# Router weights for the second half of chunk 0 by broadcast transfers, with earlier gathers and a ring of products in reused places

### Which function is being tuned?

```python
topk_idx, topk_w = _router(x, gate_w, e_bias)
combine = zeros((T, N_EXPERTS)).at[arange(T)[:, None], topk_idx].add(topk_w)
h = relu2(einsum('th,eih->tei', x, up_w))
h = h * combine[:, :, None]
moe_out = einsum('tei,ehi->th', h, down_w)
shared = relu2(x @ shared_up_w.T) @ shared_down_w.T
return moe_out + shared            # then a residual and a layer norm
```

### Which lines change?

Blocks 8 to 15 of chunk 0 (g = 10 to 17) now take their weights from transfers too, so the spread matmul is left for g = 2 to 9 alone. There are two gathers: chunk 0's stands right behind the turning of the weights, chunk 1's in step g = 3 (it was in step 5). ACT copies the rows out in steps 2 and 4 (it was step 7). SP writes both sets of rows to DRAM, and only then issues the broadcasts, four for chunk 0 and eight for chunk 1, of 512 KB each as before. The four for chunk 0 go into a new buffer, `weights_wide0`; the room comes from the five products `hid`, which get places in `up_raw`, `squares` and `x2_own_tok` that nobody reads any more.

```diff
@@ -81,7 +81,7 @@
         m["wp"] = sb("wp_centered", [P, P])
         bank = [ctx.enter_context(nc.psum_tensor(f"bank{k}", [P, CH], F32)) for k in range(8)]
 
-        m["rows"] = nc.dram_tensor("combine_rows", [NE, CH], F32, kind="Internal").ap()
+        m["rows"] = nc.dram_tensor("combine_rows", [ONTOK // CH, NE, CH], F32, kind="Internal").ap()
         first_layer(nc, t, m, bank)
         second_layer(nc, t, m, bank, out)
 
@@ -935,7 +935,10 @@
         LEAD, LAG = 24, 3
         TURN = 4
         NH = LEAD + 3
-        r, h = ([sb(f"{n}{k}", [P, CH]) for k in range(NR)] for n in ("relu", "hid"))
+        flat = lambda ap: ap.rearrange("p a b -> p (a b)")
+        r = [sb(f"relu{k}", [P, CH]) for k in range(NR)]
+        h = [flat(m["up_raw"][:, 3 * TT:4 * TT, :])] + [flat(m["sq"][:, a:a + TT, :]) for a in (SQ["Wd"], SQ["Wq"])] + [
+            flat(m["tok"][:, :, :])[:, c * CH:(c + 1) * CH] for c in range(OCH)]
         h2 = [sb(f"relu_sq{k}", [P, CH]) for k in range(NH)]
         oT = [m["x2T"][:, c * CH:(c + 1) * CH] for c in range(OCH)]
         x4 = [m["up_raw"][:, TT * c:TT * (c + 1), :] for c in range(OCH)]
@@ -945,10 +948,13 @@
 
 
         GROUP = 4
-        by_dma = lambda g: BLOCKS[g][0] == OCH - 1
-        cr = m["up_raw"][0:NE, 2 * TT:3 * TT, :].rearrange("p a b -> p (a b)")
-        rows_mm, rows_out, rows_in = sem("rows_mm"), sem("rows_copied"), sem("rows_in_dram")
-        wide_in = [sem(f"weights_wide_in{n}") for n in range(NRB // GROUP)]
+        FROM = (NRB // 2, 0)
+        by_dma = lambda g: BLOCKS[g][1] >= FROM[BLOCKS[g][0]]
+        cw0 = sb("weights_wide0", [P, NRB - FROM[0], CH])
+        wides = (cw0, cw)
+        cr = [flat(m["up_raw"][0:NE, a:a + TT, :]) for a in (0, 2 * TT)]
+        rows_mm, rows_out, rows_in = sem("rows_mm"), sem("rows_copied"), [sem(f"rows_in_dram{c}") for c in range(OCH)]
+        wide_in = [[sem(f"weights_wide_in{c}_{n}") for n in range((NRB - FROM[c]) // GROUP)] for c in range(OCH)]
 
         power_set = sem("power3_set")
         sums_mm, raw_mm, dv, pw = sem("bn_sums_mm"), sem("raw_qk_mm"), sem("bn_step"), sem("bn_rstd")
@@ -996,7 +1002,6 @@
             ahead = lambda s: s + LEAD - min(LEAD - LEAST, max(0, s - TAPER + SLOW) // SLOW)
             return range(max(0, ahead(g - 1) + 1), min(ahead(g) + 1, NB2))
 
-        GATHER = SB + 3
 
         def squared(eng, g):
 
@@ -1024,14 +1029,17 @@
 
         @block.sync
         def _(e):
-            e.wait_ge(rows_out, 1)
-            e.dma_start(m["rows"], cr[:, :]).then_inc(rows_in, 16)
-            e.wait_ge(rows_in, 16)
-            for n in range(NRB // GROUP):
-                rows = m["rows"][2 * n * GROUP:2 * (n + 1) * GROUP, :].rearrange("(j x) t -> x j t", x=2)
-                for x in range(2):
-                    e.dma_start(cw[x * INTER:(x + 1) * INTER, n * GROUP:(n + 1) * GROUP, :],
-                                rows[x:x + 1].broadcast_to([INTER, GROUP, CH])).then_inc(wide_in[n], 16)
+            for c in range(OCH):
+                e.wait_ge(rows_out, c + 1)
+                e.dma_start(m["rows"][c], cr[c][:, :]).then_inc(rows_in[c], 16)
+            for c in range(OCH):
+                e.wait_ge(rows_in[c], 16)
+                for n in range((NRB - FROM[c]) // GROUP):
+                    first = 2 * (FROM[c] + n * GROUP)
+                    rows = m["rows"][c, first:first + 2 * GROUP, :].rearrange("(j x) t -> x j t", x=2)
+                    for x in range(2):
+                        e.dma_start(wides[c][x * INTER:(x + 1) * INTER, n * GROUP:(n + 1) * GROUP, :],
+                                    rows[x:x + 1].broadcast_to([INTER, GROUP, CH])).then_inc(wide_in[c][n], 16)
             for n in range(NHALF):
                 c, _, ts = half(n)
                 e.wait_ge(normed4[c], HT * (n % 2 + 1))
@@ -1116,6 +1124,7 @@
             def gather(c):
 
                 e.wait_ge(R.c_out, c + 1)
+                need(e, rows_out, c)
                 first_unit = sel[:, :, :].rearrange("p j (x u) -> p (j x) u", u=INTER)[:, :, 0]
                 e.matmul(O[1][0:NE, :], first_unit, R.cT[:, c * CH:(c + 1) * CH], start=True, stop=True).then_inc(rows_mm, 1)
 
@@ -1160,12 +1169,13 @@
                     for b in range(SB):
                         down(b)
                     R.turn(e, CT)
+                    gather(0)
                 for b in ups(g):
                     up(b)
                 if 0 <= g < NB2:
                     spread(g)
-                if g == GATHER:
-                    gather(OCH - 1)
+                if g == SB + 1:
+                    gather(1)
                 if SB + LAG <= g < NB2 - SB + LAG:
                     down(g - LAG)
                     if g - LAG == NB + TURN:
@@ -1223,9 +1233,10 @@
                 if g == SB:
                     for c in range(OCH):
                         R.copy(e, CT, c)
-                if g == GATHER + 2:
-                    e.wait_ge(rows_mm, 1)
-                    e.activation(cr[:, :], O[1][0:NE, :], ACT.Copy).then_inc(rows_out, 1)
+                if g in (SB, SB + 2):
+                    c = int(g > SB)
+                    e.wait_ge(rows_mm, c + 1)
+                    e.activation(cr[c][:, :], O[1][0:NE, :], ACT.Copy).then_inc(rows_out, 1)
                 for b in ups(g):
                     relu(b)
                 for b in ups(g - 1):
@@ -1362,8 +1373,9 @@
                 if routed(g):
                     i = routed_before(g)
                     if by_dma(g):
-                        e.wait_ge(wide_in[BLOCKS[g][1] // GROUP], 32)
-                        wk = cw[:, BLOCKS[g][1], :]
+                        c, j = BLOCKS[g]
+                        e.wait_ge(wide_in[c][(j - FROM[c]) // GROUP], 32)
+                        wk = wides[c][:, j - FROM[c], :]
                     else:
                         e.wait_ge(c_mm, i + 1)
                         wk = C[i % 2][:, :]
```

### Where does the old version spend its time?

One profiled execution on the slowest core, in us unless ns is written; L12 is line 12 of the kernel. 1 busy time (PEld: TensorE's weight loads), 2 busy tenths in 40 slices (PEclk: granted clock), 3 DMA queues, 4 the chain that ended last, 5 costly groups with the idle time before them and its releaser, 6 DMA issues. The chain is left out here.

```text
span 218.9 us, 3947 instructions; the slowest of 8 cores (213.8 to 218.9 us)
## 1 busy us (share of the span) xinstructions
PE 199.4 (91%) x1182; PEld 147.2 (67%) x1182; DVE 163.0 (74%) x451; ACT 143.4 (66%) x431; POOL 118.3 (54%) x151
## 2 busy tenths in 40 slices
PE   7379999996999999999999978999999899999990
PEld 6146677985879988898977755958887454554450
DVE  2467649999998899999989935256999535588925
ACT  3245689996969998899986568447999522322200
POOL 7450144499956899777775335442999411130402
PEclk9955699999699999999999999979999999999997
DMA  5999771400140002300000000000000029994011
GB/s 124 298 322 231 232 254 46 102 5 1 38 99 14 1 0 60 88 0 3 0 1 0 3 1 1 0 3 0 1 0 0 3 58 200 216 214 92 4 44 49
DMA packets 8741, 15.38 MB, mean 70 GB/s; under 512 B 1707, under 2 KB 5520, under 8 KB 8080
## 3 DMA queue, kind: packets, MB, share of 16 engines
q1 hardware_dynamic: 8210, 14.62, 25.5%
q0 software_dynamic: 112, 0.39, 1.1%
q10 hardware_dynamic: 398, 0.12, 0.3%
HBM read 12.58 MB, written 0.59 MB: 60 GB/s over the span
## 5 line engine op out<-in xcount | busy, mean ns | idle before, releaser
L1263 POOL TENSOR_TENSOR relu_sq<-relu 128x512 f32<-128x512 f32 x23 | 24.6, 1088 | 23.6 <-ACT relu L1214 23.5
L1214 ACT ACTIVATE relu<-bank 128x512 f32<-128x512 f32 x36 | 20.6, 597 | 16.7 <-PE bank L1113 16.4
L1133 PE MATMUL bank<-hid,dn 128*128 128x512 f32 x64 | 30.2, 594 | 0.0
L381 PE MATMUL bank<-squares,k_sq 128*128 128x128 f32 x128 | 18.0, 284 | 3.7 <-DVE k_sq L639 3.5
L489 ACT ACTIVATE square_unused<-bank 128x128 bf16<-128x128 f32 x64 | 17.1, 303 | 5.0 <-PE bank L330 3.6
L497 ACT ACTIVATE x_tok<-bank,rstd 128x128 f32<-128x128 f32 x64 | 18.2, 368 | 3.2 <-issue 2.4
L752 POOL TENSOR_SCALAR var_eps<-square_sum 128x4 f32<-128x4 f32 x16 | 3.1, 193 | 31.2 <-ACT square_unused L489 31.2
L134 POOL TENSOR_TENSOR norm_rstd<-norm_var_eps,norm_power 128x4 f32<-128x4 f32 x16 | 18.8, 1175 | 2.0
L1374 DVE TENSOR_TENSOR hid<-bank,relu_sq 128x512 f32<-128x512 f32 x16 | 10.9, 691 | 12.0 <-PE bank L1128 12.0
L149 ACT ACTIVATE x_tok<-z,norm_rstd 128x128 f32<-128x128 f32 x56 | 17.9, 398 | 3.0 <-POOL norm_rstd L134 3.0
L761 POOL TENSOR_TENSOR diff<-x_ch_sb 128x512 f32<-128x512 f32 x16 | 19.2, 1197 | 1.2 <-ACT x_ch_sb L503 1.2
(11 more groups left out here) (217 smaller groups left out, 488.9 us busy)
## 6 DMA issues: line engine op xcount, KB each, us to landing
weights_wide<-combine_rows SPq DMA_DIRECT2D x8, 512.0 KB, 13.1
x_ch<-in_xT SPq DMA_DIRECT2D x3, 1024.0 KB, 12.8
h_stacked<-h_hi SPq DMA_DIRECT2D x24, 64.0 KB, 2.0
up_raw<-in_up SPq DMA_DIRECT2D x1, 1152.0 KB, 20.8
dn<-in_dn SPq DMA_DIRECT2D x1, 1152.0 KB, 23.9
x_ch<-in_xT SPq DMA_DIRECT2D x2, 512.0 KB, 6.9
h_stacked<-h_lo SPq DMA_DIRECT2D x12, 64.0 KB, 2.1
squares<-in_squares SPq DMA_DIRECT2D x1, 512.0 KB, 10.0
```

The source lines that it names most:

```text
L381: last = e.matmul(VP[:, k * P:(k + 1) * P], k2[p][:, k * P:(k + 1) * P], sq("W_v"), start=True, stop=True)
L1133: e.matmul(O[c][:, :], m["dn"][:, j, :], src[:, :], start=(g % NB == 0), stop=(g in (NB - 1, NB2 - SB - 1)), skip_group_check=True).then_i ...
L1214: e.activation(r[g % NR][:, :], U[g % 3][:, :], ACT.Relu).then_inc(s_r, 1)
L1263: e.tensor_tensor(h2[g % NH][:, :], r[g % NR][:, :], r[g % NR][:, :], ALU.mult).then_inc(s_h2, 1)
```

### How fast was the old version?

| | us |
|---|---|
| median of 3 runs (lowest, highest) | 220.12 (219.59, 221.14) |
| the profiled execution, time | 221.27 |
| its span on the slowest core (all cores) | 218.9 (213.8 to 218.9) |
| mean granted TensorE clock of that core | 0.947 |
| PE busy | 199.4 (91%) |
| DVE busy | 163.0 (74%) |
| ACT busy | 143.4 (66%) |
| POOL busy | 118.3 (54%) |

### What was expected?

The prediction took TensorE's matmul chain as the bound before, and the broadcasts' pace as the bound for chunk 1 after: +3.5 us of waits - 1.6 us of saved work = +1.9 us, giving 222.0 us, range 220.0 to 223.3.

### Did it help?

The edit cost 1.2% of the run time.

The changed kernel takes 222.59 us (median of 4 runs, 221.94 to 224.19) where the kernel before takes 220.19 us beside it. The ratio is 1.0118, with a 95% interval of 1.0074 to 1.0163: slower by 1.2%, with 2.4 us between the medians. The profiled execution has a span of 220.7 us on its slowest core, core 4; before it was 218.9 us, on core 1.

What follows compares the result with a forecast made beforehand.

Steps and rivals of the forecast that it cites:

- the three outcomes: Whole kernel's time: faster by over 1%, chance 0.07; within 1%, 0.55; slower by over 1%, 0.38.
- The saving: TensorE's matmul chain after the router: eight spreads of 0.22 us go, one gather of 0.23 us comes, 1.6 us less.
- The pace: Queue of wide router weights: twelve 512 KB broadcasts, first issued at 175.0 us, landing 6.7 us later, then every 2.46 us.
- The end: End of routed blocks: twelfth broadcast lands at 208.8 us; product 0.69 us and four down matmuls 3.44 us end at 212.9.
- The wait: TensorE in chunk 1, at the pace of the transfers: some 3.5 us of waiting in all ahead of its last three groups.
- The sum, +1.9 us: Whole kernel: 3.5 us of TensorE waiting less 1.6 us of saved work, with the tail unchanged.
- The way to the other side: Broadcasts start a microsecond earlier and flow faster than 2.46 us each, last landing by 205.3 us: 1.6 us kept, 218.5 us.

### Why was the prediction right?

The forecast was 222.0 us, between 220.0 and 223.3, slower by 0.9%; the measured time is 222.59 us, slower by 1.2% (interval 0.7 to 1.6%). Of the three outcomes it had named, it gave most to a change within 1%, and 0.38 to slower by over 1%, which is where the measured ratio lies.

**The main cause.** The DMA engines are already full with the eight broadcasts for chunk 1. The four new ones, for the last eight routed blocks of chunk 0, stand ahead of them in the same queue, so chunk 1's router weights come too late (the last lands 36.7 to 38.4 us behind the turn of the router's weights, where it was 29.8 to 31.4 us), DVE's products wait for them, and TensorE waits for the products. The measure below is the *stretch*, the time on each core from that turn (the weights' transposes on TensorE) to the end of the routed blocks:

| spreads for blocks 8 to 15 of chunk 0 | extra broadcasts | stretch, us | time, us (kernel before beside it) |
|---|---|---|---|
| on TensorE (before) | none | 40.48 | 220.19 |
| on TensorE, with the early gathers and reused places | none | 40.62 to 40.65 | 220.64 (220.69) |
| on TensorE, as above | four | 40.66 to 43.57, mean 42.3 | 222.66 (220.69) |
| gone | none, these blocks multiplied by another tile already in SBUF | 38.79 to 38.81 | 217.73 (221.02) |
| gone for four blocks | two | 39.71 to 39.74 | 220.25 (221.02) |
| gone (the change) | four | 41.48 to 42.84, mean 42.1 | 222.59 (220.19) |

Without the four broadcasts the removal of the spreads is a gain of 1.83 us; with them it gives 0.2 us, and the broadcasts cost 42.1 - 38.8 = 3.3 us.

**The saving: 1.6 us of TensorE's work, if the weights are in time.** That was eight spreads of 0.22 us less one gather of 0.23 us. Right: with those blocks multiplied by a tile that was already in SBUF, so that they waited for nothing, the stretch fell from 40.48 to 38.81 us, 1.67 us. The early gathers with all that comes along cost 0.16 us.

**The pace: a broadcast of 512 KB every 2.46 us, the first issued at 175.0 us.** Right: one every 2.35 us on the slowest core and 2.35 to 2.51 over all cores, and 174.85 us. That the time of day fits so well is in part luck, as the slowest core before and the slowest core after are two different ones, and the turn happened to start at 170.42 us on the one and at 170.49 us on the other. The DMA engines moved 221 to 227 GB/s with a busy share of 1.07, about what they did with eight broadcasts (211 to 215 GB/s, up to 1.06), so more transfers meant later ones. The Trainium skill, in "DMA: Bandwidth & Descriptors", section "Issuing engines are not separate DMA queues", says that all issuing engines share the same 16 DMA engines. No run here issued the broadcasts from a second engine, so whether that would help was not tried.

**The end: the last of the twelve broadcasts lands at 208.8 us, and the routed blocks end 4.1 us behind it, at 212.9 us.** The end was met, 212.83 us, but by luck, as the terms were off and cancelled. The last broadcast landed at 207.8 us, 1.0 us earlier, and the end came 5.0 us behind it. The 4.1 us were a product (0.69 us) and four down matmuls (3.44 us), with nothing for the first matmul behind a wait: in a run in which the last landing was on the chain itself, these eight records took 3.70 us, and from landing to end it was 4.47 us. The rest, some 0.6 us on this core, is DVE's, a term that the prediction left out: the statistics of chunk 0's norm, 0.8 us twice, come between the products of three neighbouring blocks. These belong to the third of chunk 1's four groups (four blocks that share a pair of broadcasts), whose weights landed late, at 203.6 us, so the statistics stood in the chain. On this core the chain therefore passes through that landing and not through the last one. With these steps moved ahead of the late group the end was 4.27 to 4.35 us behind the last landing on all cores, counted to the start of the next matmul in the timeline; in the changed kernel it was 4.43 to 5.00 us. The norm steps thus cost 0.1 to 0.7 us from core to core.

**The wait: some 3.5 us of TensorE in all, ahead of its last three groups.** Right in size: the stretch of 42.18 us on the slowest core is 3.4 us over the 38.81 us that TensorE needs alone. The place was partly wrong. From the start of one matmul to the start of the next the delays add up to 3.3 us (of which the profile lists 2.10 us as idle): about 0.7 ahead of the second group, 1.0 ahead of the third, and 1.3 within the third, behind the norm steps. Ahead of the fourth and last group there is no wait to speak of; by then TensorE was late enough.

**The sum, +1.9 us.** Measured +2.4 us between the medians, and the interval of the ratio spans 1.6 to 3.6 us, so the forecast lies inside it. In the profiled run the stretch grew by 1.7 us on the slowest core and by 1.6 us on average. The prediction took one core for all. Before, all stretches agree within 0.02 us, as TensorE paces them; after, the transfers do, and they differ by 1.4 us from core to core. The slowest core counts, so this scatter may add to the time; that was not isolated.

**The way to the other side** was that the broadcasts flow fast enough for the last to land by 205.3 us, 34.9 us behind the turn, when it would be wanted. It landed at 207.8. With ten broadcasts instead of twelve (spreads gone for four blocks) the last landed 32.4 to 34.5 us behind the turn, in time, and the saving for four blocks came out whole in the stretch: 39.7 us.

### What carries over to other kernels?

Work moved from a busy engine to a transfer queue is free only until the queue is full: count the bytes ahead of each consumer, at the rate the trace shows, and compare the landing of the *last* transfer with the moment at which it is wanted. Transfers for an early consumer push back those for a later one; with half the dose (two extra broadcasts) TensorE's stretch kept all of its smaller saving, 0.75 us, while the full dose (four) turned a saving of 1.67 us into a loss of 1.6 us. Once an engine waits for a late landing, side work that stood between its products at no cost comes to stand in the chain (here 0.1 to 0.7 us), so look there as well.

### What was not expected of the hardware?

**A short stop of TensorE can cost more than its length.** In one kernel the spreads and the extra broadcasts were both left out, and the last eight routed blocks of chunk 0 waited for chunk 1's first pair of broadcasts instead. There DVE waited 3.52 us on one core, TensorE hardly stopped (its busy time was 1.83 us of the 2 us around it), the clock stayed at 1.00 and the stretch was 39.25 us. On another DVE waited 5.13 us and TensorE stood still for 2.35 us; the granted clock fell to 0.62 and 0.52 in the next two windows of 2 us, and the stretch was 43.11 us: 1.6 us more of waiting, 3.9 us more of stretch. On that core a group of four matmul records took 3.32 us where 1.88 is usual. A third core stopped for 1.43 us and then 0.32 us, and the granted clock in the 2 us from 188 us on was 0.76; its stretch was 42.74 us. The lower level is 1.2 GHz, as against 2.4 GHz. The Trainium skill, in "TensorE: Matmul & The Clock Gate", section "Part 1: The HAM clock gate", says that activity of the array lifts its clock from 1.2 to 2.4 GHz and that idling lets it fall back; the trace agrees, with 0.52 granted behind the stop. In the changed kernel the profile lists TensorE's waits in three or four pieces per core, of 0.3 to 1.2 us each, and up to the tail the clock stayed at 1.00 on every core.

**The queue's pace scatters.** The last of twelve broadcasts landed between 36.2 and 38.9 us behind the turn, over the 24 cores of three profiled kernels that issue twelve. The pace is not the same on all cores of one run, either: in the kernel with the stop just told, one of the cores that stopped for 2.35 us got 236 to 251 GB/s, and its broadcasts landed every 2.16 us; another core got 206 to 217 GB/s, and its broadcasts landed every 2.49 us. With fewer transfers than TensorE needs time for, that scatter is invisible: all stretches then agree within 0.03 us.
